# Third layer of a four-layer model: the recurrence's first layer placed ahead of the shared part and the experts, its second and third layer interleaved by batch at their seam

### What is the reference?

```python
# mixer: three layers, each on the output of the one before
for l in range(3):
    xn = layernorm(inp, ln_gamma[l], ln_beta[l])
    gate, hidden = jnp.split(jnp.einsum('bsd,de->bse', xn, W[l]) + b[l], 2, axis=2)
    out = mingru_scan(gate, hidden, h_prev)      # h[t] = (1 - z) h[t-1] + z g(hidden), along the sequence
    inp = out + inp
# feed-forward part, of the same input x
expert_out = sum over the 16 experts e of cw[e] * ((silu(x @ wg[e]) * (x @ wu[e])) @ wd[e])
shared = sigmoid(x @ shared_gate_w) * (silu(x @ Sg) * (x @ Su) @ Sd)
ffn = expert_out + shared
```

### What was edited?

The first layer of the recurrence is taken out of the loop over three and stands, on every engine, behind the routing and ahead of the shared part. GpSimd sends five tiles of rows, does that layer's four powers, and sends the other 27. TensorE's shared part and the loads of the experts' rows wait for the end of that layer, since the experts' buffers now lie over all of the recurrence's tiles but its input. Behind the experts come layers two and three, written out. Where the second ends and the third begins, the batches are interleaved on TensorE and VectorE. ScalarE waits for the experts' stores once, at the start of this stage. The fetches are split 3, 18 and 11, with a semaphore for each half, and VectorE's second weighting of fetched rows moves behind the candidates of the third layer. The bodies of the steps are those of before and are left out here.

```diff
         def gate_first_vector(dve, step, layer):
-            dve.wait_ge(rows_back[layer], 16 * TILES * (1 if layer == 0 else 2))
+            dve.wait_ge(first_rows_back, 16 * TILES * (layer + 1))
             rows = fetched[layer]
...
@@ -968,6 +970,8 @@
             if layer == 2:
 
                 step(dve.tensor_tensor(rows[:, 0, :, :], rows[:, 0, :, :], g_out[:, :, :], ALU.add))
+            if layer > 0:
+                dve.wait_ge(second_rows_back, 16 * TILES * layer)
             other = xn[:, :, :] if layer == 0 else rows[:, 1, :, :]
             step(dve.tensor_tensor(g_out[:, :, :], other, expert_weight(1), ALU.mult))
...
+        def gru_gates_tensor(pe, l):
+            pe.wait_ge(gru_set, l + 1)
+            for b in range(BATCH):
+                pe.wait_ge(gru_affine, BATCH * l + b + 1)
+                pe.matmul(banks[:, b, :], gru_w[:, 0, :], centred[:, b, :], start=True, stop=True)
+                pe.matmul(banks[:, 4 + b, :], gru_w[:, 1, :], centred[:, b, :], start=True, stop=True).then_inc(gru_gates, 1)
+
+        def gru_pass_tensor(pe, l):
+            for part in (gru_mean_tensor, gru_var_tensor, gru_spread_tensor):
+                for b in range(BATCH):
+                    part(pe, l, b)
+            gru_gates_tensor(pe, l)
+
+        def gru_rest_tensor(pe):
 
...
+            gru_pass_tensor(pe, 1)
+            gru_mean_tensor(pe, 2, 0)
+            gru_mean_tensor(pe, 2, 1)
+            gru_var_tensor(pe, 2, 0)
+            gru_mean_tensor(pe, 2, 2)
+            gru_var_tensor(pe, 2, 1)
+            gru_spread_tensor(pe, 2, 0)
+            gru_mean_tensor(pe, 2, 3)
+            gru_var_tensor(pe, 2, 2)
+            gru_spread_tensor(pe, 2, 1)
+            gru_var_tensor(pe, 2, 3)
+            gru_spread_tensor(pe, 2, 2)
+            gru_spread_tensor(pe, 2, 3)
+            gru_gates_tensor(pe, 2)
             for t in range(TILES):
+                if t % 4 == 0:
+                    pe.wait_ge(gru_out, 3 * BATCH + t // 4 + 1)
                 ins = pe.transpose(banks[:, t // 4, (t % 4) * P:(t % 4 + 1) * P], gru_in[:, t // BT, (t % BT) * P:(t % BT + 1) * P],
                                    C["ident"])
                 if t % 4 == 3:
...
+        def gru_rest_vector(dve, step):
+            gru_norm_vector(dve, 1)
+            gru_cands_vector(dve, step, 1)
+            gru_out_vector(dve, step, 1, 0)
+            gru_out_vector(dve, step, 1, 1)
+            gru_centre_vector(dve, 2, 0)
+            gru_out_vector(dve, step, 1, 2)
+            gru_centre_vector(dve, 2, 1)
+            gru_eps_vector(dve, 2, 0)
+            gru_out_vector(dve, step, 1, 3)
+            gru_eps_vector(dve, 2, 1)
+            gru_centre_vector(dve, 2, 2)
+            gru_scale_vector(dve, 2, 0)
+            gru_centre_vector(dve, 2, 3)
+            gru_eps_vector(dve, 2, 2)
+            gru_scale_vector(dve, 2, 1)
+            gru_eps_vector(dve, 2, 3)
+            gate_first_vector(dve, step, 2)
+            gru_scale_vector(dve, 2, 2)
+            gru_scale_vector(dve, 2, 3)
+            gru_cands_vector(dve, step, 2)
+            gate_second_vector(dve, step, 2)
+            gate_sum_vector(dve, 2)
+            for b in range(BATCH):
+                gru_out_vector(dve, step, 2, b)
             gate_silu_vector(dve, step, 2)
...
+        def gru_rest_scalar(act):
+            act.wait_ge(rows_stored[2], 16 * 12)
+            with act.Fori(1, 3) as l:
+                gru_pass_scalar(act, l)
             gate_scalar(act, 2)
 
...
+        def gru_first_gpsimd(pool, step, sends):
+
+            gru_weights_gpsimd(pool, step, 0)
+            for _ in range(5):
+                next(sends)
+            gru_rstds_gpsimd(pool, 0)
+            for _ in sends:
+                pass
+
+        def gru_rest_gpsimd(pool, step):
             fetches = fetch_rows(pool, 2, 12)
-            for l in range(3):
-                if l > 0:
-
-                    pool.wait_ge(gru_cand, BATCH * l)
-                    gru_weights_gpsimd(pool, step, l)
-                for b in range(BATCH):
-                    pool.wait_ge(gru_var_eps, BATCH * l + b + 1)
-                    pool.tensor_tensor(gru_rstds[:, b, :], gru_vars[:, b, :], minus_half[:, 0:BT], ALU.pow)\
-                        .then_inc(gru_rstd, 1)
-                for _ in range((16, 16, 0)[l]):
-                    next(fetches)
+            pool.wait_ge(gru_cand, BATCH)
+            gru_weights_gpsimd(pool, step, 1)
+            for _ in range(3):
+                next(fetches)
+            gru_rstds_gpsimd(pool, 1)
+            for _ in range(18):
+                next(fetches)
+            pool.wait_ge(gru_cand, BATCH * 2)
+            gru_weights_gpsimd(pool, step, 2)
+            gru_rstds_gpsimd(pool, 2)
+            for _ in fetches:
+                pass
 
...
-        f2 = Region(0, LATE)
+        f2 = Region(2 * 1024, 15 * 1024)
...
+            pe.wait_ge(gru_out, 2 * BATCH)
...
+            sp.wait_ge(gru_out, 2 * BATCH)
...
-            gru_weights_gpsimd(pool, step, 0)
+            gru_first_gpsimd(pool, step, send_rows(pool, 2))
             experts2_gpsimd(pool)
-            gru_gpsimd(pool, step)
+            gru_rest_gpsimd(pool, step)
...
+            gru_pass_scalar(act, 0)
             shared_scalar(act)
             experts2_scalar(act)
-            gru_scalar(act)
+            gru_rest_scalar(act)
...
+            gru_input_vector(dve)
+            dve.wait_ge(gru_out, BATCH)
+            gru_norm_vector(dve, 0)
+            gru_cands_vector(dve, step, 0)
+            for b in range(BATCH):
+                gru_out_vector(dve, step, 0, b)
             shared_vector(dve, step)
-            gru_input_vector(dve)
             experts2_vector(dve, step)
-            gru_vector(dve, step)
+            gru_rest_vector(dve, step)
...
+            gru_pass_tensor(pe, 0)
             shared_tensor(pe)
             experts2_tensor(pe)
-            gru_tensor(pe)
+            gru_rest_tensor(pe)
```

More of the change, by code:

```diff
@@ L788, in build @@
         rows_sent = [sem(f"rows_sent{n}") for n in range(3)]
-        rows_back = [sem(f"rows_back{n}") for n in range(3)]
+        first_rows_back = sem("first_rows_back")
+        second_rows_back = sem("second_rows_back")
         rows_stored = [sem(f"rows_stored{n}") for n in range(3)]
@@ L805, in send_rows @@
                         in_=xn[:, t, :], in_offset=None).then_inc(rows_sent[layer], 16)
+                    yield
         def fetch_rows(pool, layer, stores):
@@ L815, in fetch_rows @@
                         in_=rows_out[layer], in_offset=bass.IndirectOffsetOnAxis(ap=slots[:, n, t:t + 1].bitcast(U32), axis=0))\
-                        .then_inc(rows_back[layer], 16)
+                        .then_inc(first_rows_back if k == 0 else second_rows_back, 16)
                     yield
@@ L1818, in build @@
         cand = gr("cand", [P, BATCH, SEQ])
[L1819 to L1822, removed]
+        gr_small = Region(15 * 1024, LATE)
+        gru_w = gr_small("gru_w", [P, 2, P])
+        gru_p = gr_small("gru_p", [P, 5])
+        gru_vars = gr_small("gru_vars", [P, BATCH, BT])
+        gru_rstds = gr_small("gru_rstds", [P, BATCH, BT])
         gru_all = Region(LATE)("gru_all", [P, 3, 2 * P + 4])
@@ L1841, in build @@
         gru_copied = sem("gru_copied")
-        def gru_tensor(pe):
-            pe.wait_ge(f2_out, 4 + 12)
-            with pe.Fori(0, 3) as l:
-                for b in range(BATCH):
[L1849 to L1869, removed]
@@ new lines, in gru_mean_tensor, with gru_var_tensor @@
+        def gru_mean_tensor(pe, l, b):
+            pe.wait_ge(gru_out, BATCH * l + b + 1)
+            pe.matmul(banks[:, b, :], inv_d[:, :], gru_in[:, b, :], start=True, stop=True).then_inc(gru_mean, 1)
+        def gru_var_tensor(pe, l, b):
+            pe.wait_ge(gru_squared, BATCH * l + b + 1)
+            for t in range(BT):
+                ins = pe.matmul(banks[:, 4 + b, t:t + 1], spread[:, b, t * P:(t + 1) * P], inv_d[:, 0:1],
+                                start=True, stop=True)
+            ins.then_inc(gru_var, 1)
@@ new lines, in gru_spread_tensor @@
+        def gru_spread_tensor(pe, l, b):
+            pe.wait_ge(gru_rstd, BATCH * l + b + 1)
+            for t in range(BT):
+                ins = pe.matmul(banks[:, 4 + b, t * P:(t + 1) * P], bcast(gru_rstds[:, b, t:t + 1], (P, P)), C["ident"],
+                                start=True, stop=True)
+            ins.then_inc(gru_spread, 1)
+        def gru_gates_tensor(pe, l):
[4 more added lines that the diff above has]
+                pe.matmul(banks[:, 4 + b, :], gru_w[:, 1, :], centred[:, b, :], start=True, stop=True).then_inc(gru_gates, 1)
@@ L1880, in gru_input_vector @@
                 dve.tensor_copy(gru_in[:, b, :], xnT[:, b * SEQ:(b + 1) * SEQ]).then_inc(gru_out, 1)
[L1882 to L1886, removed]
-            gate_silu_vector(dve, step, 2)
[L1889 to L1903, removed]
```

(70 more changed lines are left out.)

### Where does the old version spend its time?

One profiled execution on the slowest core, in us unless ns is written; L12 is line 12 of the kernel. 1 busy time (PEld: TensorE's weight loads), 2 busy tenths in 40 slices (PEclk: granted clock), 3 DMA queues, 4 the chain that ended last, 5 costly groups with the idle time before them and its releaser, 6 DMA issues.

```text
span 1035.4 us, 18648 instructions
## 1 busy us (share of the span) xinstructions
PE 771.9 (75%) x6144; PEld 519.6 (50%) x6145; DVE 649.3 (63%) x1119; ACT 429.3 (41%) x938; POOL 313.2 (30%) x454
## 2 busy tenths in 40 slices
PE   3868877345097888999975556879753799999984
PEld 3446444243057887555545336756332565555432
DVE  3612566767672434788754642455787878888678
ACT  3312222151025464676755103342344117777653
POOL 2511444425710102454201471176512021111001
PEclk9889999757668989999985777995675959999998
DMA  9944000002740301333150014220420362222001
GB/s 337 326 134 128 16 13 13 13 16 76 261 99 22 99 22 43 80 81 80 43 113 0 31 51 140 68 65 25 111 79 16 146 170 57 56 55 55 3 0 41
DMA packets 73457, 82.42 MB, mean 80 GB/s; under 512 B 11200, under 2 KB 57024, under 8 KB 73152
## 3 DMA queue, kind: packets, MB, share of 16 engines
q1 hardware_dynamic: 65888, 64.22, 21.5%
q0 software_dynamic: 7520, 17.58, 5.8%
HBM read 47.30 MB, written 34.08 MB: 79 GB/s over the span
## 4 chain that ended last, share of the span: by engine, by line
PE 54%; DVE 23%; issue 8%; POOL 5%; ACT 5%; DMA 3%; ACTq 1%; SPq 1%; DVEq 0%; POOLq 0%
PE banks L1389 7%; PE banks L1342 6%; PE banks L1314 5%; POOL rows_in L803 4%; PE banks L1718 4%; PE banks L1725 3%; PE banks L628 2%; PE banks L889 2%; PE banks L1319 2%; PE banks L373 2%; PE banks L1861 2%; PE banks L1364 2%; PE banks L1854 2%; PE banks L2160 2%; DVE arena L1916 1%
## 5 line engine op out<-in xcount | busy, mean ns | idle before, releaser
L1505 DVE TENSOR_REDUCE arena<-banks 128x1 f32<-128x384 f32 (+3 forms) x352 | 206.1, 637 | 53.2 <-PE banks L1322 50.0
L1599 ACT ACTIVATE arena<-banks 128x512 f32<-128x512 f32 x320 | 177.0, 598 | 82.2 <-PE banks L1364 73.2
L1314 PE MATMUL banks<-arena 56*128 56x384 bf16 (+3 forms) x512 | 134.4, 328 | 28.1 <-DMA arena<-k_rows 26.0
L1342 PE MATMUL banks<-arena 56*128 56x384 bf16 (+3 forms) x512 | 121.5, 308 | 8.3 <-ACT arena L1599 5.6
L803 POOL DMA_INDIRECT rows_in<-xn,slots x80 | 83.7, 1046 | 78.6 <-DVE slots L756 38.9
L1319 PE MATMUL banks<-masks 64*128 64x128 bf16 (+2 forms) x352 | 92.3, 262 | 0.0
L813 POOL DMA_INDIRECT arena<-rows_out,slots x80 | 82.1, 1027 | 22.4 <-issue 22.1
L1389 PE MATMUL banks<-arena 128*18 128x512 f32 (+3 forms) x1024 | 88.4, 440 | 0.0
L1364 PE MATMUL banks<-masks 64*128 64x256 bf16 (+1 forms) x320 | 80.6, 252 | 0.0
L1342 PEld LDWEIGHTS banks<-arena 56*128 56x128 bf16 x512 | 42.0, 94 | 67.0 <-ACT arena L1599 50.5
L1322 PE MATMUL banks<-masks 64*128 64x64 bf16 (+2 forms) x352 | 75.2, 214 | 0.0
(11 more groups left out here) (292 smaller groups left out, 1694.2 us busy)
## 6 DMA issues: line engine op xcount, KB each, us to landing
arena<-q_rows SPq DMA_DIRECT2D x32, 224.0 KB
arena<-k_rows SPq DMA_DIRECT2D x32, 224.0 KB
rows_out<-arena POOLq DMA_DIRECT2D x22, 256.0 KB, 3.1
arena<-in_L_ffn_W SPq DMA_DIRECT2D x16, 256.0 KB, 3.2
rows_in<-zeros SPq DMA_DIRECT2D x1, 3072.0 KB, 18.4
q_rows<-arena SPq DMA_DIRECT2D x8, 384.0 KB, 2.4
k_rows<-arena SPq DMA_DIRECT2D x8, 384.0 KB, 3.6
arena<-rows_in SPq DMA_DIRECT2D x12, 256.0 KB, 3.2
```

The lines of the kernel that those rows point to most:

```text
L1314: pe.matmul(banks[:, bank, g * length:(g + 1) * length], stack_q[rows_at, h, qt * P:(qt + 1) * P], stack_k[rows_at, h, 0:length], start=(g ...
L1342: pe.matmul(banks[:, bank, col:col + SEQ - kt * P], stack_k[rows_at, h, kt * P:(kt + 1) * P], stack_q[rows_at, h, kt * P:SEQ], start=start ...
L1505: dve.tensor_reduce(neg_max[:, st.t % 2, first:first + heads, qt], banks[:, bank, 0:heads * length].rearrange("p (g l) -> p g l", g=heads) ...
L1599: act.activation(to, scores, ACT.Exp).then_inc(at_exp, 1)
```

### How long did it take before?

| what | value |
|---|---|
| device time, median of 3 runs | 1035.44 us (1035.26 to 1037.04) |
| the profiled execution: own time / span | 1037.08 us / 1035.4 us |
| busy share of the span: TensorE, VectorE, ScalarE, GpSimd | 75%, 63%, 41%, 30% |
| granted TensorE clock, mean of the span | 0.84 |
| 579 to 621 us: busy TensorE, VectorE, GpSimd; granted clock | 22.5, 19.9, 31.9 us; 0.77 |
| 621 to 660 us: busy TensorE, VectorE, ScalarE; granted clock | 26.1, 12.3, 12.2 us; 0.85 |
| 690 to 720 us: busy TensorE, VectorE, GpSimd; granted clock | 21.9, 20.2, 19.4 us; 0.63 |
| 745 to 780 us: busy TensorE, VectorE, ScalarE; granted clock | 19.2, 27.8, 13.4 us; 0.70 |

### What did the forecast say?

The prediction took the kernel as a chain from routing's end through first layer, shared part, experts and two more layers; its terms summed to 200.6 us against 198.6, 2 us more than before, giving 1037 us, range 1029 to 1043.

### Faster or slower?

Run time went up by 1.4%.

| | before | after |
|---|---|---|
| device time, median | 1035.63 us | 1051.8 us (1045.09 to 1051.88) |
| ratio, 95% interval | | 1.0139 (1.0116 to 1.0161) |
| profiled execution: time / span | 1037.08 / 1035.4 us | 1051.76 / 1050.1 us |

What follows compares the result with a forecast made beforehand.

Steps and rivals of the forecast that it cites:

- the forecast's sum: From the end of routing to the last VectorE step: 200.6 us, 2 us more than before.
- The last layer at 38.5 us: Third recurrence layer, behind the experts: interleaving gives back perhaps 2 us, centring and second weighting cost about 3; 38.5 us.
- VectorE's second weighting, moved behind ScalarE's sigmoids in the last layer: about 3 us: Third layer: centring delays the last scan and the weighting, once done during the sigmoids, lands behind them; about 3 us.
- The batches interleaved where the last layer follows the one before it give back 2 us: Seam of second and third layer: interleaving lets TensorE start earlier and gives back perhaps 2 us.
- The second layer at 35.2 us: Behind the experts: 33.7 us plus 1.5 for ScalarE's earlier wait for the stores and three fetches ahead of the powers.
- The shared part comes onto the path, 34 us: Ahead of the experts: it ran under the sends for nothing, must now follow the first layer, and takes 34 us.
- The experts (48.5 forecast: The experts' stage, behind the shared part, takes 48.5 us, where it took 48.8 before.
- The first layer (40 forecast): Ahead of the shared part: starts on four whole means in a row at the low clock, rather 40 us than 35.8.
- 4.4 us from the shared part to the experts: TensorE only issues ahead of a pass of the experts, 4.4 us once hidden under the wait for rows.
- The strongest way to the other side: Denser work keeps TensorE's clock up in first layer, shared part and seam: some 9 us off, ending at 1028 us.

### Why was the prediction wrong?

Forecast were 1037 us, 1029 to 1043; measured were 1051.8. The main cause: two recurrence layers behind the experts must now hide the 32 fetches of expert rows that GpSimd issues one by one, and VectorE's weighting of the fetched rows. Before, there were three: the fetches lay under the first two, and the weighting under the third. With half of the fetches left out and the second weighting put back ahead of the candidates, the changed kernel took 1036.3 us, 0.9997 (0.998 to 1.0014) of the time before, while the changed kernel run beside these took 1050.0 us. Half of the fetches alone account for 5.5 to 5.6 us of the last layer in the traces and for 9.2 us between the medians; what makes up the rest is not settled. Of the 11.5 us by which the stages of the profiled execution of 1050.1 us exceed the forecast's sum, the last layer has 7.3.

- **The last layer at 38.5 us: the step that failed.** It was sized by TensorE's steps at the low clock and by the place of the second weighting, as if GpSimd, which raises the variances to the power -1/2, were free. It took 45.8 us. From one fetch to the next GpSimd needed 1.25 us, and up to 2.0 at some places. Eighteen of them, begun at 724.86, held up the power of the last layer to 751.7 where its variance was out at 746.9; on TensorE that put off the first spread by 2.8 us. The other eleven held up the second weighting by 2.5 us at the end. With half of the fetches gone, the layer was 5.5 us shorter. The numbers for it lay in the trace of before: 32 fetches took GpSimd from 682.55 to 704.3 and from 717.46 to 739.3, under two layers, 43.6 us, and a third layer had none.
- **VectorE's second weighting, moved behind ScalarE's sigmoids in the last layer: about 3 us, together with its two centrings ahead of the last scan of the layer before.** The mechanism was right and the size too small: with half of the fetches left out, putting the weighting back ahead of the candidates gave 4.4 us in the median and 4.6 in the trace, its whole length.
- **The batches interleaved where the last layer follows the one before it give back 2 us.** Net of the centrings' cost nothing was seen: with that interleaving alone, the kernel before took 1036.84 us, ratio 0.9996 (0.9978 to 1.0014). That doesn't rule out 2 us less what the centrings cost; the two were not tried apart.
- **The second layer at 35.2 us.** It took 37.7, where the first layer behind the experts took 33.7 before. Three fetches stand ahead of its powers: the first variance was out at 717.8 and its power began at 720.68. ScalarE squared 2.3 us after the centred tile was there, when the stores had landed. The two overlap, and the spreads start 2.9 us later after the layer's begin than before (10.1 and 7.1); the two centrings between its last scans, 0.6 us each, come to the rest. These were read from the trace and not tried apart.
- **The shared part comes onto the path, 34 us, and uses up what the move saves: right.** It took 35.3. Left out, it took 28.0 us from the changed kernel (1049.98 to 1021.95) and nothing from the kernel before (1.0009, 0.999 to 1.0029). Without it on both sides the changed kernel was 15.6 us faster. The experts (48.5 forecast, 47.8 measured) were right too. The first layer (40 forecast) took 39.2 us in the profiled execution of 1050.1 us, but 34.8 to 34.9 in the four other traces with the layer moved, so its 40 was right for one execution and not for every one.
- **4.4 us from the shared part to the experts.** It was 6.4. The queue begins to load the rows only when TensorE has come past the shared part, and the chain has the load (657.83 to 660.74) and behind it 3.2 us of issue. The forecast counted the rows as loaded by then. How much of the 2.0 us more is the load's was not tried apart.
- **The strongest way to the other side, a clock kept up by denser work, 9 us.** In the first layer it came in some executions: its granted clock was 0.67 in the one of 1050.1 us and 0.79 in another of the changed kernel, of 1044.5 us, with the layer 4.4 us shorter; the shared part took 35.2 to 35.3 us in both. In the last two layers it did not come: 0.78 and 0.69, against 0.81 and 0.68 in the first and third layer behind the experts before, so the clock doesn't explain the loss there:

```profile
711.70:749.50 37.80, 29.58 (x109) 19.35 (x109) 23.26 (x35) 13.75 (x22) 28.80 (x29) 0.78 0.20 56
749.50:795.20 45.70, 21.04 (x81) 13.35 (x81) 29.24 (x33) 13.37 (x19) 20.74 (x19) 0.69 0.40 111
```

These are the busy times by stretch after the change (stretch, length, then busy us and count of TensorE's matmuls and weight loads, VectorE, ScalarE, GpSimd; granted clock, DMA share, GB/s). GpSimd is busy for 20.7 us of the last layer; in that of before it was 6.0.

### What carries over to other kernels?

Moving a stage forward into a gap pushes out what filled the gap: before counting its length as saved, ask what ran there for nothing and where that goes. Then do the same at the place it came from, for every engine: a stage taken away also takes the cover from under which another engine, here GpSimd with its fetches, did work that no chain showed. For that engine, add up its work between the event that releases it and the event that needs it, and compare with the time that is left.

### What did the runs show of the hardware?

A power of GpSimd waits for a VectorE instruction that began just ahead of it. A power takes 1.0 us, but the one that started at 759.43, just after VectorE's first weighting of 2.28 us (759.27 to 761.55, both inputs in SBUF), took 2.98, as GpSimd's timeline after the change shows:

```profile
757.64 1.01 POOL L2005 TENSOR_TENSOR arena<-arena,minus_half 128x4 f32<-128x4 f32 x1 [3.97 <-DVE arena L1943]
759.43 2.98 POOL L2005 TENSOR_TENSOR arena<-arena,minus_half 128x4 f32<-128x4 f32 x1 [0.78 <-DVE arena L1943]
```

It ends 0.86 us after the weighting, as if it had waited for that to end. The kernel before shows the same: 2.98 us from 752.11, beside a weighting from 751.95 to 754.23. The Trainium skill says ("SBUF — State Buffer", section "Who interferes with whom") that a VectorE instruction with two inputs in SBUF contends with a GpSimd instruction that reads SBUF, and that the order of issue decides which of them blocks; the 2.98 us agree.

A fetch shows it too: the one that began at 776.76, while VectorE's sum L972 ran from 775.55 to 777.83, took 1.90 us instead of 0.95 and ended 0.83 us after the sum. Between 733.78 and 740.48 the fetches took 1.43 to 1.50 us each, with VectorE at the candidates and the first scan; one at 731.23, beside the first candidate, took 0.95. What lengthens those was not tried apart.

The same stage at another clock: in the profiled execution of 1050.1 us the first recurrence layer took 39.2 us at a granted clock of 0.67, in that of 1044.5 us it took 34.8 at 0.79. TensorE's rows for the spreads, the first execution and then the second:

```profile
594.05 6.42 PE L1862 MATMUL banks<-const,arena 128*128 128x128 f32 x32
```

```profile
588.99 3.82 PE L1862 MATMUL banks<-const,arena 128*128 128x128 f32 x32
```

In both, TensorE had been idle for 10.2 us ahead of the layer and began it at the lower of its two levels, 1.2 GHz. In the first execution the spreads ran at that level again, in the second at the higher one, 2.4 GHz. So in one and the same program this stage behind such a pause varied by 4.4 us.
